# First graph layer: 15 turns of edge aggregation beside the projections and 5 beside the second half of the keys, in place of 10 and 10

### Which function is being tuned?

```python
# graph convolution, first layer
agg = jax.ops.segment_sum(x[nbr], dst, num_segments=n)
cnt = jax.ops.segment_sum(jnp.ones((nbr.shape[0],), x.dtype), dst, num_segments=n)
mean = agg / jnp.maximum(cnt, 1.0)[:, None]
gnn = x @ W1.T + b1 + mean @ W2.T + b2            # 6250 nodes, 106250 edges, 256 wide
# attention, first layer
qkv = (x @ Wqkv.T + bqkv).reshape(B, N, 3, H, D)  # projections
qn, kn = _normalize(q) * (scale * temperature), _normalize(k) * scale
kv_mod = jnp.einsum('bhni,bhnj,bhne->bhije', kn, kn, vN)               # keys
y = A * jnp.einsum('bhni,bhnj,bhije->bhne', qn, qn, kv_mod) + ...      # queries
```

### Which lines change?

A round's number of turns becomes a parameter: three in the projections, two in the first half of the keys, one in the second half. The number of rounds stays 5 and the number of slots too, so 240, 160 and 80 steps are spread over the slots that held 160 each. Three tables say beside which pair each half's load, masks and indices stand, for rounds of one, two and three turns; the table for two turns is the order of before. Apart from this, the zeroing of a buffer at the start of the second layer's aggregation is cut into pieces of 149 elements instead of 122.

```diff
-def round_steps(do, turn, slot, slots):
-    first, last = slot * 2 * U // slots, (slot + 1) * 2 * U // slots
-    for t in (0, 1):
+def round_steps(do, turn, turns, slot, slots):
+    first, last = slot * turns * U // slots, (slot + 1) * turns * U // slots
+    for t in range(turns):
         lo, hi = max(first, t * U), min(last, (t + 1) * U)
         if lo < hi:
             do(turn + t, lo - t * U, hi - t * U)
...
+LOADS = {1: {1: (1,), 3: (2,)},
+         2: {0: (1,), 1: (2,), 2: (3,), 4: (4,)},
+         3: {0: (1, 2), 1: (3,), 2: (4,), 3: (5,), 4: (6,)}}
+MIDDLE = {1: {},
+          2: {2: (("rows", 2),)},
+          3: {0: (("masks", 1),), 2: (("rows", 3),), 3: (("rows", 4),), 4: (("rows", 5), ("masks", 6))}}
+END = {1: {1: (("masks", 1), ("rows", 1)), 3: (("masks", 2),), 4: (("rows", 2),)},
+       2: {0: (("masks", 1), ("rows", 1)), 1: (("masks", 2),), 2: (("masks", 3),), 3: (("rows", 3),),
+           4: (("masks", 4), ("rows", 4))},
+       3: {0: (("rows", 1), ("masks", 2)), 1: (("rows", 2), ("masks", 3)), 2: (("masks", 4),), 3: (("masks", 5),),
+           4: (("rows", 6),)}}
...
-def vector_middle(graph, dve, turn, p):
-    if p == 2:
-        graph.vector_rows(dve, turn + 1, 0)
...
+def vector_part(graph, dve, turn, turns, part, last):
+    for what, h in part:
+        if not (last and h >= 2 * turns):
+            if what == "masks":
+                graph.vector_masks(dve, turn + h // 2, h % 2)
+            else:
+                graph.vector_rows(dve, turn + h // 2, h % 2)
...
 def qkv0_phase(nc, g, w, graph):
...
         SLOTS = 4 * FIVE
+        IN_ROUND = 3
...
-                        i, turn = a * FIVE + p, a * 2
+                        i, turn = a * FIVE + p, a * IN_ROUND
...
-                        vector_middle(graph, dve, turn, p)
+                        vector_part(graph, dve, turn, IN_ROUND, MIDDLE[IN_ROUND].get(p, ()), last)
                         if begun:
                             divided(i - 1)
                         biased(i)
-                        vector_end(graph, dve, turn, p, last)
+                        vector_part(graph, dve, turn, IN_ROUND, END[IN_ROUND].get(p, ()), last)
...
         SLOTS = 6 * FIVE
-        first_turn = 2 * ROUNDS0 * (1 + q)
+        first_turn = ROUNDS0 * (3 + 2 * q)
+        IN_ROUND = 2 - q
...
-                for a in range(0, T * AW, 122):
-                    last = dve.memset(cut(g.XN, a, [1, min(122, T * AW - a)]), 0.0)
+                for a in range(0, T * AW, 149):
+                    last = dve.memset(cut(g.XN, a, [1, min(149, T * AW - a)]), 0.0)
```

More of the change, by code:

```diff
@@ L409, in round_steps, with sync_pair @@
             do(turn + t, lo - t * U, hi - t * U)
[L412 to L418, removed]
+LOADS = {1: {1: (1,), 3: (2,)},
[9 more added lines that the diff above has]
+           4: (("rows", 6),)}}
+def sync_pair(graph, sp, turn, turns, p, last):
+    for h in LOADS[turns].get(p, ()):
+        if not (last and h >= 2 * turns):
+            graph.sync_half(sp, turn + h // 2, h % 2)
 def vector_start(graph, dve, turn):
@@ L523, in pairs @@
                     for p in range(FIVE):
-                        sync_pair(graph, sp, a * 2, p, last)
+                        sync_pair(graph, sp, a * IN_ROUND, IN_ROUND, p, last)
                         i = a * FIVE + p
@@ L660, in slot @@
                 def slot(turn, n):
-                    round_steps(lambda t, lo, hi: graph.scalar_steps(act, t, lo, hi), turn, n, SLOTS)
+                    round_steps(lambda t, lo, hi: graph.scalar_steps(act, t, lo, hi), turn, IN_ROUND, n, SLOTS)
                 def pairs(a, first, last):
                     for p in range(FIVE):
-                        i, turn = a * FIVE + p, a * 2
+                        i, turn = a * FIVE + p, a * IN_ROUND
                         if not (first and p == 0):
@@ L700, in _ @@
                 with pool.Fori(0, ROUNDS0) as a:
-                    for m in range(4):
-                        graph.pool_half(pool, a * 2 + m // 2, m % 2)
+                    for m in range(2 * IN_ROUND):
+                        graph.pool_half(pool, a * IN_ROUND + m // 2, m % 2)
             @block.tensor
@@ L738, in slot @@
                 def slot(turn, n):
-                    round_steps(lambda t, lo, hi: graph.tensor_steps(pe, t, lo, hi), turn, n, SLOTS)
+                    round_steps(lambda t, lo, hi: graph.tensor_steps(pe, t, lo, hi), turn, IN_ROUND, n, SLOTS)
                 def pairs(a, first, last):
                     for p in range(FIVE):
-                        i, turn = a * FIVE + p, a * 2
+                        i, turn = a * FIVE + p, a * IN_ROUND
                         end = last and p == FIVE - 1
@@ L810, in pairs @@
                         i = a * FIVE + p
-                        sync_pair(graph, sp, first_turn + a * 2, p, last)
+                        sync_pair(graph, sp, first_turn + a * IN_ROUND, IN_ROUND, p, last)
                         for u in (0, 1):
@@ L838, in slots @@
                     for n in range(first, last):
-                        round_steps(lambda t, lo, hi: graph.scalar_steps(act, t, lo, hi), turn, n, SLOTS)
+                        round_steps(lambda t, lo, hi: graph.scalar_steps(act, t, lo, hi), turn, IN_ROUND, n, SLOTS)
                 def pairs(a, last):
-                    turn = first_turn + a * 2
+                    turn = first_turn + a * IN_ROUND
                     for p in range(FIVE):
@@ L859, in _ @@
                 with pool.Fori(0, ROUNDS0) as a:
-                    for m in range(4):
-                        graph.pool_half(pool, first_turn + a * 2 + m // 2, m % 2)
+                    for m in range(2 * IN_ROUND):
+                        graph.pool_half(pool, first_turn + a * IN_ROUND + m // 2, m % 2)
             @block.vector
@@ L883, in pair @@
                         if u == 0:
-                            vector_middle(graph, dve, turn, p)
-                    vector_end(graph, dve, turn, p, end)
+                            vector_part(graph, dve, turn, IN_ROUND, MIDDLE[IN_ROUND].get(p, ()), end)
+                    vector_part(graph, dve, turn, IN_ROUND, END[IN_ROUND].get(p, ()), end)
                 vector_start(graph, dve, first_turn)
@@ L934, in pair @@
                                 last.then_inc(s_acc, 1)
-                            round_steps(lambda t, lo, hi: graph.tensor_steps(pe, t, lo, hi), first_turn + a * 2,
-                                        p * 6 + u * 3 + r, SLOTS)
+                            round_steps(lambda t, lo, hi: graph.tensor_steps(pe, t, lo, hi), first_turn + a * IN_ROUND,
+                                        IN_ROUND, p * 6 + u * 3 + r, SLOTS)
                 zero(True, False).then_inc(s_zero, 1)
```

### What did one profiled run look like?

One profiled execution on the slowest core, in us unless ns is written; L12 is line 12 of the kernel. 1 busy time (PEld: TensorE's weight loads), 2 busy tenths in 40 slices (PEclk: granted clock), 3 DMA queues, 4 the chain that ended last, 5 costly groups with the idle time before them and its releaser, 6 DMA issues. The chain is left out here.

```text
span 5177.8 us, 87312 instructions
## 1 busy us (share of the span) xinstructions
PE 3571.2 (69%) x14952; PEld 2231.9 (43%) x14955; DVE 3378.3 (65%) x9271; ACT 1719.6 (33%) x5377; POOL 2901.1 (56%) x2436
## 2 busy tenths in 40 slices
PE   0587677667899999662784895666666664329993
PEld 0344322222677777552562564333333332316662
DVE  4666576676999999664446556777777777315555
ACT  1344344343232223110002452666666652101110
POOL 1666588688788888404331224777777771442220
PEclk9899887788999999865557997888888885559996
DMA  8567677676666676752224102444444442421215
GB/s 287 101 122 129 108 118 114 99 118 99 109 102 102 104 105 104 175 157 86 84 89 135 58 27 79 118 118 119 118 118 120 118 116 70 155 98 61 64 62 169
DMA packets 419073, 574.25 MB, mean 111 GB/s; under 512 B 63941, under 2 KB 354076, under 8 KB 416533
## 3 DMA queue, kind: packets, MB, share of 16 engines
q0 software_dynamic: 185920, 285.92, 31.2%
q1 hardware_dynamic: 224350, 254.40, 16.2%
q10 hardware_dynamic: 8716, 33.03, 1.6%
HBM read 317.74 MB, written 256.22 MB: 111 GB/s over the span
## 5 line engine op out<-in xcount | busy, mean ns | idle before, releaser
L355 POOL DMA_INDIRECT agg<-rows,idx x880 | 1522.8, 1731 | 436.2 <-ACT rows L333 206.3
L2687 POOL DMA_INDIRECT ring<-projected,ix x880 | 859.1, 976 | 335.2 <-issue 241.1
L2976 PE MATMUL pa<-weighted,one_hot 128*128 128x264 f32 x1760 | 696.6, 512 | 293.4 <-DVE weighted L2814 280.4
L368 PE MATMUL pr<-XN,mt 128*128 x1760 | 660.1, 464 | 21.0 <-ACT mt L339 0.5
L2976 PEld LDWEIGHTS pa<-weighted,one_hot 128*128 128x128 f32 x1760 | 340.7, 230 | 560.3 <-DVE weighted L2814 269.7
L339 ACT ACTIVATE mt<-pm 128x128 f32<-128x128 f32 x880 | 241.8, 275 | 755.5 <-PE pm L377 745.3
L1848 POOL DMA_INDIRECT expert_out<-yo,row_i x190 | 183.4, 965 | 551.6 <-DVE row_i L1897 496.8
L333 ACT ACTIVATE rows<-pr 128x260 f32<-128x260 f32 x880 | 340.6, 387 | 301.1 <-PE pr L368 268.4
L2814 DVE TENSOR_TENSOR weighted<-ring,step_weight 128x264 f32<-128x264 f32 x880 | 364.3, 419 | 79.2 <-issue 76.0
L2823 DVE TENSOR_TENSOR XN<-pa,XN 128x264 f32 x880 | 376.5, 428 | 40.8 <-DVE XN L2823 30.0
L1111 PE MATMUL py<-z,WS 128*128 128x256 f32 x1700 | 399.6, 379 | 0.8 <-DVE z L1016 0.8
(11 more groups left out here) (389 smaller groups left out, 6115.7 us busy)
## 6 DMA issues: line engine op xcount, KB each, us to landing
src_rows<-srows SPq DMA_DIRECT2D x110, 512.0 KB, 5.0
agg<-WS ACTq DMA_DIRECT2D x16, 1625.0 KB, 27.4
agg_in<-agg SPq DMA_DIRECT2D x40, 650.0 KB, 7.1
xi<-expert_in SPq DMA_DIRECT2D x190, 128.5 KB, 2.1
expert_in<-zeros SPq DMA_DIRECT2D x47, 514.0 KB, 15.9
y_in<-expert_out SPq DMA_DIRECT2D x30, 640.0 KB, 5.7
agg<-rows,idx POOLq DMA_INDIRECT x880
ring<-projected,ix POOLq DMA_INDIRECT x880, 2.8
```

Of the source, the lines that this page charges most:

```text
L355: pool.indirect_dma_start(out=self.g.agg[a][:, :], out_offset=bass.IndirectOffsetOnAxis(ap=self.IDX[:, h, j:j + 1], axis=0), in_=self.R[:, ...
L368: pe.matmul(self.pr[:, j % 2, 0:GW], self.MT[:, j % 4, :], cut(self.g.XN, at * GW, [1, GW]), start=True, stop=True).then_inc(self.s_r, 1)
L2687: pool.indirect_dma_start(out=RG[:, b, j, :], out_offset=None, in_=flat(g.xp, 0, [XW, NP], [1, XW]), in_offset=bass.IndirectOffsetOnAxis(a ...
L2976: pe.matmul(pa[:, j % 4, 0:AW], OH[:, j % 4, :], PR[:, j % 4, :], start=True, stop=True).then_inc(s_pa, 1)
```

### How long did it take before?

| what | before |
|---|---|
| time, median of 3 runs | 5175.35 us (5174.88 to 5175.37) |
| profiled execution, its own time | 5179.58 us |
| its span | 5177.8 us |
| mean granted TensorE clock | 0.819 |
| TensorE busy | 3571.2 us (69%) |
| VectorE busy | 3378.3 us (65%) |
| ScalarE busy | 1719.6 us (33%) |
| GpSimd busy | 2901.1 us (56%) |
| of it the 880 scatters, L355 | 1522.8 us, 1731 ns each |

### Faster or slower?

The edit cost 2.2% of the run time.

| what | before | after |
|---|---|---|
| time, median of 4 runs each | 5175.11 us (5169.07 to 5175.37) | 5283.51 us (5282.96 to 5295.09) |
| ratio, 95% interval | | 1.0218 (1.02 to 1.0235) |
| profiled execution, its own time | 5179.58 us | 5295.09 us |
| its span | 5177.8 us | 5293.2 us |
| projections, first scatter to first scatter of the next stage | 427.5 us | 613.9 us |

The change makes the kernel 108.4 us slower. By stage, in the two profiled executions: the projections grow by 186.4 us, the second half of the keys shrinks by 72.0 us, and the other stages move by a few us. The profiled execution of the changed kernel is the longest of its four, 11.6 us over their median, so that the profiled spans differ by 115.4 us and not by 108.4.

The account below looks back on a forecast made before the run. It took the loop through TensorE, ScalarE and VectorE, TensorE fullest, to bound the projections, and GpSimd's scatters the second half of the keys. Projections +78 us and keys -87 us sum to -9 us: 5166 us, range 5128 to 5210 us.

Parts of the forecast that it names:

- what the turns add to the projections: In the projections, 80 moved steps at about 0.9 us of TensorE each, about 71 us, plus 7 us of blocking: +78 us.
- longer blocking: In the projections, slots holding two or three steps make the second wait behind ScalarE's squares: 7 us added.
- 0.67 us a step for the rows: In the projections, TensorE's time per step for the rows, from 106.6 us over some 155 steps; part of 0.9 us.
- its rival: In the projections, two mask builds between two pairs' evictions add 100 us; time 5210 us; slower outcome given chance 0.33.
- That GpSimd allows it: In the projections, 240 steps at 1.64 us plus about 0.2 us of issue need 442 us, under 491 us available.
- What the second half of the keys gives back: In the second half of the keys, VectorE's halved mask and index work shortens the stage from 329 to 242 us: -87 us.
- The way to the other side: In the projections, VectorE's loop exceeds 20 us a pair, +100 us; keys return only 65; 5210 us; slower chance 0.33.

### Why was the prediction wrong?

The forecast was 9 us faster; the kernel became 108.4 us slower. **The main cause is that five more turns of the aggregation lengthen the projections, the stage that they were moved into, by 186.4 us (427.5 to 613.9 us), not by the steps' work alone but by waits in the order of three engines, and the second half of the keys, the stage that they were taken from, gives back only 72.0 us.**

**The step that failed: what the turns add to the projections, taken as 71 us of TensorE's work and 7 us of longer blocking.** The work was sized a little short: TensorE's busy time in the stage rose by 91.5 us in the changed kernel, and by 79.4 us between two kernels whose steps stand in the same two places of each pair. (The forecast's 0.67 us a step for the rows is 106.6 us over 159 steps; over the 155 that it names it is 0.69 us, and the work 73 us.) The blocking, at 7 us, was far too small. The runs divide the 186.4 us in this way, in the order in which the causes were taken away:

- 64.5 us are VectorE standing for loads and index buffers. With the loads of two mask builds issued one pair earlier and six index buffers in place of two, the projections took 549.4 us in place of 613.9 us, and the kernel 5226.15 us. Either edit alone gave 42 us. The forecast's sum had nothing for this: it counted the masks' work and named two builds between two copies only in its rival, without asking when each build's load is issued and when its buffer is free. Before, VectorE waited 6.4 us for GpSimd and not at all for loads.
- 20 us are steps that stand right ahead of a pair's second products and right behind them, two or three in each place, where a second step waits for a mask copy behind ScalarE's squares. With these steps moved to the two other places of the pair the projections fell by a further 55.1 us with 15 turns, and by 34.8 us with 10; the difference came with the change. The forecast had seen this blocking and priced it at 7 us.
- 101.6 us is what the 80 steps cost where neither of the two holds them up much (392.7 us with 10 turns, 494.2 us with 15). 79.4 us of it is TensorE's busy time. The other 22 us were not taken apart; with 15 turns and these waits removed GpSimd stood for only 20.4 us waiting for rows, and its scatters with the rest of their idle time fill 451.6 us, so GpSimd's own rate may be part of it.

The parts are not independent: loads and buffers gave 42.2 and 41.7 us singly but 64.5 us together, as VectorE, freed of one wait, ran into the next. With some 70 us of extra work put into VectorE's order, on top of the earlier loads and the six buffers, the projections grew by 33.7 us. The granted TensorE clock of the stage, 0.92 before and 0.86 after, is a small part at most: TensorE's busy time in the stage, for the same work, lay between 394.7 and 414.2 us in all six kernels with 15 turns. A pair here is a loop through TensorE, ScalarE and VectorE, each working in its program's order, and each of them sets part of the time.

That an engine's order alone makes it stand is seen at one place after: VectorE reached a mask build at 504.5 us, stood 6.47 us for its load, and only then did the reciprocals and the copy out of the next products that stand behind it. The Trainium skill, in "PSUM — Partial Sum Buffer", section "Engine vs sequencer instructions", says that the queues of ScalarE, VectorE and GpSimd are strict FIFO; the trace agrees: the reciprocals came at 515.33 us, behind the build that began at 511.00 us.

**That GpSimd allows it: right.** The forecast said that 240 scatters need about 442 us. GpSimd was busy for 393.5 us of the 613.9 us, and with the waits removed it issued all 240 in a stage of 494.2 us. But there was little room: 451.6 us by that trace, and not 442 us.

**What the second half of the keys gives back: mechanism right, size short.** The forecast took VectorE's products (135 us), half of its other work (44 us) and an unchanged wait for ScalarE (63 us), 242 us in place of 329 us, -87 us. Measured was -72.0 us, from 346.5 to 274.5 us between the first scatters of the two stages. VectorE was busy for 182.8 us, near the 179 us forecast, and waited 68.5 us for ScalarE. The sum left out the time in which VectorE was neither busy nor waiting for ScalarE (329 - 223.4 - 63.1 = 42.5 us before), as if it went; 23.2 us of such time were left after (274.5 - 182.8 - 68.5), part of it at the stage's start and end.

**The way to the other side** that the forecast named, two mask builds between two copies and the loop through VectorE over 20 us a pair, is what happened: pairs of 21 us and, with a build in the middle, 27.4 and 31.5 us, where they had been 16.8 us on average in a stretch of ten. It was priced at +100 us, and measured +186.4 us. The builds in the middle are not the whole of it: with them left where they were, earlier loads, six index buffers and the moved steps brought the stage from 613.9 to 494.2 us.

The plan itself was not worthless: with earlier loads, six index buffers and the steps in two places of each pair, 15 turns beside the projections took 5168.74 us, ratio 0.9992 (0.9983 to 1.0002), level with the kernel before.

### What carries over to other kernels?

When work is moved beside another stage, price not only its busy time on the fullest engine but also each wait that it puts into an in-order program: when its load is issued and behind what, when its buffer comes free, and what stands behind it. Two buffers that were enough for four halves in five pairs were too few for six: the index wait rose from 6.4 to 50.0 us, and six buffers took 41.7 us off the stage. And see where the added steps stand between two links of the host's own chain: in this kernel the first step in a place needs only the mask copy of the step before it, which was made in an earlier place, but the second needs a copy that stands behind a link of the chain itself.

### What did the runs show of the hardware that was not expected?

A change in the first layer moved a loop of the second layer by tens of us. In the kernel with earlier loads and six index buffers VectorE's adds there ran from 3229.8 to 4361.2 us, 1131.4 us. With VectorE's reductions repeated in the projections, and one small spare tile for their results, they took 1173.2 us; the loop itself was not edited:

```profile
L2832 DVE TENSOR_TENSOR XN<-pa,XN x880: 412/432/434, 3229.8 to 4361.2; 128x264 f32 x176
```

```profile
L2835 DVE TENSOR_TENSOR XN<-pa,XN x880: 411/432/435, 3261.6 to 4434.8; 128x264 f32 x176
```

These are one line's instructions (shortest, median and longest in ns, first and last start) in the two kernels; the median add takes the same 432 ns. In the waits of that stage one difference is time before another of VectorE's lines that no semaphore explains, 75.8 us without the repeated reductions and 124.3 us with them (other waits moved both ways):

```profile
DVE weighted L2823 <- issue: 75.8, 54, 1.7
```

```profile
DVE weighted L2826 <- issue: 124.3, 54, 4.9
```

The kernel with 10 turns in every stage and the steps in two places of each pair lost 30 us there too (1161.5 us against 1131.2 us before). The traces show what these two kernels have in common: packets of the DMA queue that carries instructions. Over the whole execution (packets, MB, share of the DMA engines' time), first without and then with the repeated reductions:

```profile
q14 instruction: 65, 0.53, 0.0%
```

```profile
q14 instruction: 150, 1.23, 0.1%
```

The 85 more packets all fall into this loop: 93 lie in it in each of the two kernels whose loop is longer, and 8 in each of the six others. VectorE's program has the loop as 18 rounds of three turns, with 17 branches back, and the line that waits begins each turn. With the repeated reductions 17 of its waits, every third one, took 4.2 to 4.9 us, and each of these holds two of the packets; without them no wait was over 1.7 us. The kernel with 10 turns shows the same, with 17 waits of 5.0 to 5.7 us. The Trainium skill, in "Runtime: NRT & Kernel Launch", section "Instruction fetch mechanics", says that a taken branch to a target outside the fetched window waits for a fetch; the trace agrees, with two packets in each of the 17 long waits. The granted TensorE clock of the loop was 0.83 without and 0.73 with the repeated reductions, but the clock alone does not explain the loss: with six index buffers and no other edit to the changed kernel the clock was 0.77 and the loop took 1132.3 us. Why these two kernels fetch at each branch back and the others do not is open; where the loop comes to lie after an edit further up would explain it, and is only argued. For the main result it does not count: this loop took 1131.2 us both before and after the change.
